# Delta rule by transition matrices, filters four heads to a matmul, gate with tokens on partitions, layer norm tile by tile

**Profiler page.** The page is one execution under the profiler, slowest core; times in us unless marked ns, Lnnn a source line. Parts: engine busy times, 40 slices in busy tenths (PEclk is TensorE's granted clock), DMA queues, the critical chain, the costliest instruction groups (busy, mean ns, idle before and its releaser), DMA issues.

```text
span 215.3 us, 5219 instructions; the slowest of 8 cores (207.3 to 215.3 us)
## 1 busy us (share of the span) xinstructions
PE 195.3 (91%) x2348; PEld 149.7 (70%) x2348; DVE 91.6 (43%) x201; ACT 72.4 (34%) x142; POOL 60.9 (28%) x31
## 2 busy tenths in 40 slices
PE   7699993968898999999999999998788999999991
PEld 5258762856685869767978755687665459989991
DVE  0089988822589301000010744518731342314334
ACT  2053175018511214710100811474125155215340
POOL 4045959099997000000000020000006370700000
PEclk9799999679985555555575599999999999999999
DMA  5999999961800000000003989900000405000001
GB/s 129 248 309 334 236 193 254 350 223 34 364 0 0 3 0 3 3 0 3 0 3 12 328 142 363 310 26 0 0 3 0 136 12 149 0 0 3 0 0 49
DMA packets 8835, 22.73 MB, mean 106 GB/s; under 512 B 1421, under 2 KB 6606, under 8 KB 8014
## 3 DMA queue, kind: packets, MB, share of 16 engines
q1 hardware_dynamic: 7998, 21.62, 34.4%
q10 hardware_dynamic: 816, 0.79, 1.4%
HBM read 22.14 MB, written 0.26 MB: 104 GB/s over the span
## 4 chain that ended last, share of the span: by engine, by line
PE 70%; DVE 16%; issue 5%; DMA 3%; ACT 3%; SPq 0%; DVEq 0%; ACTq 0%
PE psum L816 9%; PE psum L1196 5%; PE psum L1174 5%; PE psum L1237 5%; PE psum L692 5%; PE psum L798 4%; PE psum L919 4%; PE psum L848 4%; PE psum L917 4%; PE psum L1002 4%; DMA arena<-in_xT_dram 3%; DVE arena L1275 3%; PE psum L1245 2%; PE psum L947 2%; DVE psum L1340 2%
## 5 line engine op out<-in xcount | busy, mean ns | idle before, releaser
L392 POOL TENSOR_TENSOR arena<-arena 128x2048 f32<-128x2048 f32 (+2 forms) x15 | 41.2, 2749 | 12.8 <-DMA arena<-in_gW_dram 11.8
L692 PE MATMUL psum<-arena 128*128 128x256 f32 x90 | 27.3, 445 | 1.2 <-DVE arena L1251 1.2
L692 PEld LDWEIGHTS psum<-arena 128*128 128x128 f32 x90 | 19.5, 227 | 5.4 <-DVE arena L1251 1.2
L816 PE MATMUL psum<-arena 80*32 80x24 f32 x512 | 20.6, 246 | 0.0
L816 PEld LDWEIGHTS psum<-arena 80*32 80x32 f32 x512 | 19.7, 179 | 1.2 <-issue 0.5
L408 POOL TENSOR_SCALAR arena<-arena 128x512 f32<-128x512 f32 x1 | 1.6, 1565 | 54.6 <-DMA arena<-in_Wo_dram 54.6
L413 POOL TENSOR_SCALAR arena<-arena 128x1536 f32<-128x1536 int32 x3 | 12.3, 4084 | 11.2 <-DMA arena<-in_wdT_dram 6.6
L434 ACT ACT_TABLE_LOAD x11 | 14.1, 1283 | 2.4 <-issue 2.3
L479 ACT ACTIVATE arena<-psum 80x512 f32<-80x512 f32 x16 | 9.2, 593 | 16.4 <-PE psum L798 16.4
L798 PE MATMUL psum<-arena 128*80 128x128 f32 x64 | 12.5, 341 | 2.3 <-ACT arena L479 1.8
L703 PE MATMUL psum<-arena 128*128 128x512 f32 (+1 forms) x24 | 11.3, 608 | 2.1 <-DMA arena<-in_Wk_dram 1.9
(11 more groups left out here) (197 smaller groups left out, 311.7 us busy)
## 6 DMA issues: line engine op xcount, KB each, us to landing
arena<-in_gW_dram SPq DMA_DIRECT2D x5, 2048.0 KB, 14.9
arena<-in_taps_dram SPq DMA_DIRECT2D x2, 960.0 KB, 28.4
arena<-in_ctxT_dram SPq DMA_DIRECT2D x1, 1601.0 KB, 15.9
arena<-in_ctx_dram SPq DMA_DIRECT2D x1, 1536.0 KB
arena<-in_wgT_dram SPq DMA_DIRECT2D x1, 768.0 KB, 12.4
arena<-in_wuT_dram SPq DMA_DIRECT2D x1, 768.0 KB, 4.5
arena<-in_wdT_dram SPq DMA_DIRECT2D x1, 768.0 KB, 6.5
arena<-in_xT_dram SPq DMA_DIRECT2D x2, 256.0 KB, 6.3
```

The costliest lines, as they stand in the source:

```text
L392: pool.tensor_tensor(y, x, sl(w1_raw, 0, P, r0 + n * HF, (1, n * HF)), ALU.add).then_inc(w1_add, 1)
L692: pe.matmul(bank(into, 0, P, 0, (1, 2 * P)), warm[:, 0:P], warm, start=True, stop=True, skip_group_check=True)
L816: last = pe.matmul(bank(UNIT_BANK[f], BLK * h, BLK, j * FB * NF, (1, FB * NF)), sl(win, 0, WIN, c, (D, BLK)), sl(taps, 0, WIN, c * FB * NF ...
```

**Starting point.**

| | us |
|---|---|
| median of 3 runs (range) | 216.97 (215.97 to 217.24) |
| the profiled execution's own time | 217.07 |
| its span on the slowest core | 215.3 |
| TensorE matmul busy | 195.3 (91%) |
| TensorE weight load busy | 149.7 (70%) |
| VectorE busy | 91.6 (43%) |
| ScalarE busy | 72.4 (34%) |
| GpSimd busy | 60.9 (28%) |
| chain that ended last, by engine | PE 70%, DVE 16%, issue 5%, DMA 3%, ACT 3% |

**Reference program.**

```python
# one decoder layer; x (4, 512, 256), four heads of 64
q, k, v = (silu(dwconv4(x @ W)) for W in (Wq, Wk, Wv));  beta = sigmoid(x @ Wb)
# delta rule, chunks of the sequence, state S (64 x 64 per head):
T = inv(I + strict_lower(beta k k^T));  u = T (beta v);  w = T (beta k)
for chunk i:
    u_i = u0 - w_i @ S
    o_i = q_i @ S + incl_lower(q_i k_i^T) @ u_i
    S   = S + k_i^T @ u_i
paths = [fir3(v), fir15(v), fir64(v), o, v]            # depthwise filters
stats = mean, mean square, mean abs, norm of each path, per head
logits = gelu([x, stats] @ gW1 + gb1) @ gW2 + gb2;  probs = softmax(logits / tau), mixed with eps
o = rmsnorm(sum_p probs_p * paths_p) * norm_w
x = layernorm(x + o @ Wo)
x = layernorm(x + cross_attention(x, ctx))             # 1601 keys
x = layernorm(x + (silu(x @ wg) * (x @ wu)) @ wd)      # weights int / 127
```

**Modification.**

- The scan over chunks no longer goes through u. For each chunk a 64 x 64 matrix `I - w^T k` and a matrix `k^T u` are computed, all chunks together; the chain is then one product and one eviction per step, added into PSUM on top of `k^T u`. The output is `local @ u + (q - local w) @ S`.
- u and w of a head are made by one matmul with 128 columns (v and k stand side by side in `vk`).
- A filter matmul takes one channel index of all four heads: 128 stationary columns (4 heads x 32 blocks), 96 moving columns, of which each head's quarter is kept. It runs ahead of the chain; ScalarE and VectorE share the evictions.
- The filtered values go through eight DMAs from block form to tokens on partitions. Statistics, gate and mixture work on tokens on partitions; the turns into blocks fall away.
- The q filter and q norm move from VectorE to TensorE and ScalarE. GpSimd scales the keys, and adds the gate weights in pieces of 512.
- Mixture, output projection, first layer norm, turned x1 and queries are done tile by tile, and scores of tile 0 begin before tile 1 is normed. The fills are fewer.

```diff
-FILL = {"first keys": 4, "squares": (2, 2), "last values": 2, "joined halves": 2, "scan": {3: 3, 4: 1, 5: 3}, "statistics": 4,
-        "turned statistics": 1, "mixture": 10, "turned mixture": 2, "x1": 2, "turned x1": 1, "queries": 1}
+FILL = {"first keys": 4, "squares": (2, 2), "last values": 2, "statistics": 4, "turned statistics": 1, "mixture": 8, "x1": 2}
@@ sync
+            sp.wait_ge(fir_act, FGROUPS * 2)
+            sp.wait_ge(fir_dve, FGROUPS * 2)
+            for t in range(TQ):
+                for h in range(H):
+                    n = BLK // TQ
+                    sp.dma_start(sl(paths, 0, P, t * PT + h * PH, (1, NF * DV)),
+                                 sl(fir, BLK * h + n * t, n, 0, (NF * DV, FB), (1, NF * DV))).then_inc(fir_sent, 16)
@@ tensor
-                for j in range(FCH):
-                    for h in (2 * ct, 2 * ct + 1):
-                        c = h * DV + g * FCH + j
-                        last = pe.matmul(bank(UNIT_BANK[f], BLK * h, BLK, j * FB * NF, (1, FB * NF)),
-                                         sl(win, 0, WIN, c, (D, BLK)), sl(taps, 0, WIN, c * FB * NF, (1, FB * NF)),
+                    for i in range(FCH):
+                        d = f * FCH + i
+                        last = pe.matmul(bank(2 * (f % 2), 0, P, i * SLOT, (1, H * FB * NF)),
+                                         sl(win, 0, WIN, d, (DV, H * BLK)), sl(taps, 0, WIN, d * FB * NF, (DV * FB * NF, H), (1, FB * NF)),
...
+            filters(4)
+            pe.wait_ge(u_all_ready, NQ + 2)
+            for t in range(TW):
...
+                for h in range(H):
+                    last = pe.matmul(bank(4 + t, 0, P, h * 2 * DV, (1, 2 * DV)), sl(u_all, 0, P, (t * H + h) * P, (1, P)),
+                                     sl(vk, 0, P, uw_of(t, h, 0), (1, 2 * DV)), start=True, stop=True, skip_group_check=True)
+                last.then_inc(uw_mm, 1)
+            filters(1)
...
+            for n in range(1, STEPS - 1):
...
+                    last = pe.matmul(bank(i, p0, DV, at + ct * DV, (1, DV)), sl(uw, r0, C, uw_of(t, h, 1), (1, DV)),
+                                     sl(k_tok, r0, C, t * D + h * DV, (1, DV)), start=True, stop=True, skip_group_check=True)
+            last.then_inc(trans_mm, 1)
+            for n in range(STEPS - 1):
...
+                    last = pe.matmul(bank(i, p0, DV, at + ct * DV, (1, DV)), sl(k_tok, r0, C, t * D + h * DV, (1, DV)),
+                                     sl(uw, r0, C, uw_of(t, h, 0), (1, DV)), start=(n < G and ct == 0), stop=(n == 0),
...
+            def next_state(n):
+                pe.wait_ge(state_ready, n)
...
+                    last = pe.matmul(bank(i, p0, DV, at + ct * DV, (1, DV)), sl(m_t, p0, DV, ((n - 1) * CT + ct) * DV, (1, DV)),
+                                     sl(state(n), p0, DV, ct * DV, (1, DV)), start=False, stop=True, skip_group_check=True)
+                last.then_inc(chain_mm, 1)
...
+            next_state(1)
+            for n in (4, 6, 5, 7):
+                last = queries_less(n)
+            next_state(2)
+            sum_statistics(2)
+            next_state(3)
...
+            sum_statistics(4)
+            hidden_tokens(HM * CT)
...
+            turn_mix(0)
+            project_out(0)
+            keep_warm(3, FILL["x1"])
+            turn_x1(0)
+            turn_mix(1)
+            queries(0)
+            project_out(1)
+            scores(0, 0, 3)
+            turn_x1(1)
+            scores(0, 3, 1)
+            queries(1)
             scores(1, 0, 2)
@@ vector
-            for p in range(NPATH):
-                x = sl(PATHS[p], 0, P, 0, (DV, FB), (1, DV))
-                dve.tensor_tensor(x, x, sl(pr_blk, 0, P, p, (NPATH, FB), (0, DV)), ALU.mult).then_inc(mix_dve, 1)
-            for i, x in enumerate((PATHS[0], PATHS[1], o_blk, v_blk)):
-                dve.wait_ge(mix_dve, NPATH + i)
-                dve.tensor_tensor(mix, mix, x, ALU.add).then_inc(mix_dve, 1)
+            def scale_paths(t):
+                x = sl(paths, 0, P, t * PT, (DV, H * NPATH), (1, DV))
+                dve.tensor_tensor(x, x, sl(pr, 0, P, t * H * NPATH, (1, H * NPATH), (0, DV)), ALU.mult).then_inc(scaled, 1)
+            def add_paths(t):
+                dve.wait_ge(scaled, t + 1)
+                dve.tensor_reduce(sl(mix, 0, P, t * D, (DV, H), (1, DV)), sl(paths, 0, P, t * PT, (PH, H), (1, DV), (DV, NPATH)),
+                                  AX.X, ALU.add).then_inc(mixed, 1)
...
+            scale_paths(0)
+            add_paths(0)
+            sum_squares(0)
+            normalise(0)
...
+            scale_paths(1)
+            residual_1(0)
+            add_paths(1)
+            ln_scale(0, 0, own_x[0], own_x[0], x1_ready)
```

More of the change, by code:

```diff
@@ L49 @@
 W1_SLOTS = 2
+W1_ADDS = 7
 S_CTX = 1601
@@ L296, in load_w1, with fir_half, state, state_bank @@
                             dr(a["gW1"], (D + p * ROWS * P) * HF, (ROWS * HF, P), (1, ROWS * HF))).then_inc(w1_in[p], 16)
[L299 to L306, removed]
+        def fir_half(f, first):
+            return [(bank(2 * (f % 2), BLK * h, BLK, h * FB * NF, (1, FB), (FB, NF), (SLOT, FCH)),
+                     sl(fir, BLK * h, BLK, f * FCH, (NF * DV, FB), (DV, NF), (1, FCH))) for h in range(first, first + 2)]
+        def state(n):
+            return states[:, (n - 1) * CT * DV:n * CT * DV]
+        def state_bank(n):
+            return 6 + n % G, n // G * CT * DV
+        def trans_at(n):
+            return 4 + n % G, (n - 1) // 2 * CT * DV
+        def uw_of(t, h, w):
+            return t * H * 2 * DV + h * 2 * DV + w * DV
+        ON_BANK, WO_BANK, X1T_BANK, QK_BANK = (0, 4), (1, 5), (2, 6), (3, 7)
         FFN_BANK = (0, 1, 2, 4, 5, 6, 0, 1, 2, 3, 4, 5)
@@ L389, in sum_w1 @@
                         pool.wait_ge(w1_add, adds[0])
[L390 to L397, removed]
+                    for i in range(n):
+                        x = sl(w1_raw, 0, P, r0 + i * HF, (1, HF))
+                        y = x if n > 1 else sl(w1_part, 0, P, p * HF, (1, HF))
+                        pool.tensor_tensor(y, x, sl(w1_raw, 0, P, r0 + (n + i) * HF, (1, HF)), ALU.add).then_inc(w1_add, 1)
@@ L399, in _ @@
+                    adds[0] += n
+            pool.memset(scratch, 0.0).then_inc(made, 1)
+            pool.memset(eps_l2, L2_EPS).then_inc(made, 1)
+            pool.memset(u_all, 0.0).then_inc(made, 1)
+            pool.memset(st, 0.0).then_inc(made, 1)
             pool.wait_ge(s_par, 16)
             pool.wait_ge(s_const, 16)
-            for k in range(CONV_K):
-                pool.tensor_scalar(tap_diag[:, k * P:(k + 1) * P], ident, conv_w(3, CONV_K - 1 - k), None, ALU.mult
-                                   ).then_inc(diag_ready, 1)
@@ L404, in _ @@
-            for p in range(NPATH):
+            for n in DIAG:
+                for k in range(CONV_K):
+                    pool.tensor_scalar(diag(n, k), ident, conv_w(n, CONV_K - 1 - k), None, ALU.mult).then_inc(made, 1)
+            pool.tensor_tensor(eye2, consts[:, IDENT:IDENT + C], consts[:, IDENT + C:IDENT + 2 * C], ALU.add
+                               ).then_inc(made, 1)
+            pool.tensor_copy(sl(same_head, 0, P, 0, (DV, 2), (1, DV)), sl(consts, 0, P, HEADS, (1, 2), (0, DV))
+                             ).then_inc(made, 1)
@@ new lines, in _ @@
+            sum_w1(0)
+            sum_w1(1)
+            pool.wait_ge(s_step, 3)
+            for i in range(TW // 2):
+                pool.wait_ge(k_kept, i + 1)
+                pool.tensor_tensor(sl(vk, 0, P, uw_of(2 * i, 0, 1), (2 * DV, 2 * H), (1, DV)),
+                                   sl(k_tok, 0, P, 2 * i * D, (DV, 2 * H), (1, DV)),
+                                   sl(s2neg, 0, P, 2 * i * H, (1, 2 * H), (0, DV)), ALU.mult).then_inc(kb_ready, 1)
+            for p in range(2, NPATH):
@@ L485, in _ @@
                 act.activation(k_tok[:, i * 2 * D:(i + 1) * 2 * D], bank(4 + i, 0, P, 0, (1, 2 * D)), ACT.Copy).then_inc(k_kept, 1)
+            keep_win(0)
+            keep_win(1)
+            act.wait_ge(v_conv_mm, 1)
+            act.activation(conv_dst(3), bank(PROJ_BANK[3], 0, P, 0, (1, W)), ACT.Silu).then_inc(silu_done, 1)
+            keep_win(2)
+            keep_win(3)
+            act.wait_ge(q_conv_mm, 1)
+            act.activation(qT, bank(5, 0, P, 0, (1, CT * Q)), ACT.Silu).then_inc(q_silu, 1)
+            act.wait_ge(q_silu, 1)
+            act.activation(y_q, qT, ACT.Square).then_inc(q_squared, 1)
+            for w in range(4, 8):
+                keep_win(w)
             load_table(ACT.Sqrt)
@@ L514, in _ @@
                            ).then_inc(u_all_ready, 1)
[L515 to L528, removed]
-                act.activation(sqt[:, (j % 2) * 512:(j % 2 + 1) * 512], PATHS[p], ACT.Square).then_inc(sq_ready, 1)
@@ new lines, in _, with keep_state @@
+            keep_uw(0)
+            keep_uw(2)
+            keep_fir(6)
+            def keep_state(n):
+                act.wait_ge(chain_mm, n)
+                i, at = state_bank(n - 1)
```

(189 more changed lines are left out.)

768 lines of the change are left out of this document (276 added, 492 removed).

**Predicted.** TensorE was taken to set the time from the lane solve to the turned statistics, and to be full again after 166.0 us. The sum was 217 - 43 - 7 = 167 us, range 156 to 180.

**Outcome.** Faster: a run takes 7.8% less time than it did.

The changed kernel takes 200.97 us (median of 4 runs, 199.29 to 202.61) against 217.11 us before beside it: ratio 0.922, 95% interval 0.911 to 0.934. It is faster, by 16 us, where 50 were forecast. In some executions one die shows a lower granted clock and a longer time; the ratios and intervals here leave such executions out, the medians and ranges do not.

A forecast was written before the change was run, and what follows sets the result against it.

The forecast's parts named there:

- Joins to turned statistics: Lane solve's end at 37.8 us to turned statistics at 139.0: 58 us estimated for the 101 us, 43 saved.
- statistics to first scores: Between 139.0 and 166.0 us, 27 us before the change: about 7 us saved.
- scores and rest: From the scores on, after 166.0 us: TensorE full at full clock, 49 us, nothing changes.
- u and w together: Before the turned statistics: 16 products make u and w together, 4 to 7 us.
- 124 products of 64 columns: Before the turned statistics: some 124 products of 64 columns on TensorE, 10 to 19 us.
- the price of a merged filter: 64 filter products of 96 columns, at 80 ns per 24 columns: about 20 us at half clock, 10 at full.
- the tail behind the filters: Filtered values' trips through DMA and sums on VectorE, about 8 us, lie behind the filters and beside the short chain.
- 7 us from the tile order: Between 139.0 and 166.0 us: whole-width passes become two per tile, first tile's queries no longer wait for the second; about 7 saved.
- an unchanged rest: From the scores on, nothing changes.
- The way it might have been slower: Less filling keeps half clock through scores and rest; their 49 us double, 7 lost, near 223 us; slower by over 1%: 0.03.

**Why the direction was right and the size wrong.**

**The main cause.** The change gained 16 us because TensorE's stage from the joins of the triangular inverse to the end of scan or filters shrank from 80.4 to 54.2 us; against these 26 us stand a start of the stage 5 us later and 7 us more from the scores on. Within the stage u and w in one product per head cost 6.2 us in place of 19.8, the chain over chunks became one product per step, and fills went. Two of the change's parts were losses: with the filters put back to one head per product the kernel took 191.8 us, with the mixture and first layer norm put back to both tiles together 193.9 us, with both put back 181.6 us, against 201.0 us with neither and 217.9 us for the kernel before. So what remains is worth 36 us, and merged filters and tile order gave back 19. Nine fewer matmuls on zeros alone brought the old kernel from 217.9 to 212.9 us, so about 5 us of the 36 may be fills. How the rest divides between the transition matrices and u and w, the moved weight sums, and statistics with tokens on partitions was not separated by a run.

**Where the 34 us between 167 and 201 went.** Joins to turned statistics took 78.7 us where 58 were forecast (20.7 too many), statistics to first scores 26.5 where 20 were (6.5), scores and rest 56.1 where 49 were (7.1).

**Right: most small terms, and the stage in part.** The prediction had TensorE set the time between the lane solve and the statistics. That held until the last filter (TensorE was busy 49.5 of 54.2 us); behind it the chain goes through DMA and VectorE as well. It had u and w together at 4 to 7 us (measured 6.2), and 124 products of 64 columns at 10 to 19 us (six groups of 248 records, 10.6 us).

**Wrong: the price of a merged filter.** It was scaled from the 24 moving columns, 80 ns at half clock, to 96 columns: 20 us at half clock, 10 at full. A record was then to take 160 or 80 ns. It took 222 ns at half clock and 217 at full, and the filters 29.2 us. That the price follows the clock was not so even before the change: 64 narrow records took 2.51 us, 39 ns each, at full clock (59.68 us) and at half (81.35 us):

```profile
59.68 2.51 PE psum L816 x64
...
81.35 2.51 PE psum L816 x64
```

```profile
60.00:62.00 2.00, 2.00 (x60) 2.00 (x56) 1.96 (x3) 0.11 (x1) 1.86 (x2) 1.00 0.00 0
```

What grew fourfold besides the moving side was the stationary side, 32 columns to 128, and the runs point to it as the pace: at full clock a record took 110 ns with the 128 columns side by side, half of what it took with them 64 words apart, and nothing else in the product differed. At half clock it took 217 ns even side by side, above the 160 that the moving columns give, and other products with 128 stationary columns side by side took 213 ns there though they move 128 columns. Why four products of 32 stationary columns, 39 ns each and so about 160 ns together, cost less than one of 128 no run shows. The Trainium skill, "TensorE: Matmul & The Clock Gate", section "LDWEIGHTS (loading the stationary operand)", says that a load's time follows the number of its columns, not the contraction, at about columns / 1.2 ns; that is 107 ns for 128 as an estimate from that page. By that rule the 110 ns at full clock agrees; the 217 ns at half clock are twice it, and there the measurement decides.

**Wrong: the tail behind the filters.** Sending the filtered values and summing them, about 8 us, was put beside a short chain. From the last filter at 97.0 us to the turned statistics at 116.5 us pass 19.5 us. The send is in the chain that ended last (DMA issues from 97.86 us, landing until 106.99 us, then sums), but with the eight sends moved ahead of the filters' end the kernel was at most some 2 us faster, within the noise, and the tail's median over the cores fell from 20.2 to 18.0 us: state copies, outputs, weight sums and hidden products on TensorE take nearly as long, and ScalarE's squares wait behind the state copies. Two paths of nearly the same length lay there, and the estimate had neither at its length. Also, the first join product began at 42.8 us, not 37.8: the windows stand ahead of it, and their copies on ScalarE wait behind the work of the query norm, a table load of 1.28 us among it.

**Wrong: 7 us from the tile order, and an unchanged rest.** From turned statistics to first scores the change took 26.5 us, against 27.0 before. The first tile's mixture was normed 5.8 us after the probabilities, not 9.5, but then its layer norm stood behind the second tile's addition of paths (2.27 us on VectorE), its queries behind the second tile's turn, and TensorE, busy 5.1 us of the 10 from 130 to 140 us, was at half clock from 135 to 145 us. The scores took 16.2 us in place of 12.9, with the second tile's norm, turn and a table load of 1.28 us between them. After the scores it lost 4 us more: one scaling of the second layer norm took 3.30 us in place of 0.41, as it met GpSimd's scaling of weights, and TensorE's clock fell to half behind it, from 172 us. With both tiles together the first scores came 24.4 us after the statistics, the scores took 12.7 us, no scaling on VectorE took over 0.42 us, and the time fell by 7 us. The 4 us after the scores belong to this meeting: it happened on all eight cores of the changed kernel (3.2 to 4.0 us each); on three cores of two other runs with the tile order kept it did not, and there the rest took 36.6 to 36.9 us, as before the change. The other 3 us, ahead of the scores' end, were not divided between the order and the clock.

**What remained.** With both parts put back the kernel still took 181.6 us, 15 more than forecast. The turned statistics came at 105.96 us in that run and the first scores 24.2 us later, where the forecast has 95.8 and 20; no run undid the late start, and of the tail behind the filters only the send was moved.

**The way it might have been slower** was a clock at half through the scores and the rest. It came in two short stretches after the statistics, not throughout.

**What to carry to other kernels.**

When several small matmuls are merged, price the merged shape from a record with as many stationary columns and the same spacing, not from the moving columns alone, and look in the trace whether the old price follows the clock before halving it: here four products of 32 stationary columns cost about 160 ns and one of 128 cost 222. Splitting a stage in two pipelined tiles can lose when the second tile's work stands in front of the first tile's on an engine that works in written order, and a moved GpSimd instruction may land on a VectorE instruction it never met before. Before taking a wait off the critical path, look for the second path that ends at nearly the same time.

**What the runs showed of the hardware.**

A filter record with 128 stationary fp32 columns 64 words apart took 217 to 222 ns at either clock; with the columns side by side it took 217 ns at 1.2 GHz and 110 ns at 2.4 GHz. A narrow one, 32 stationary columns 256 words apart and 24 moving, took 39 ns at either clock. The stretch of filters from 67.8 to 82.0 us was granted 1.2 GHz throughout while TensorE's matmul and weight load showed no gap.

VectorE and GpSimd in the changed kernel, each engine's own timeline:

```profile
169.19 3.30 DVE L1487 TENSOR_SCALAR arena<-arena 128x256 f32<-128x256 f32 x1
```

```profile
168.26 4.08 POOL L437 TENSOR_SCALAR arena<-arena 128x1536 f32<-128x1536 int32 x1 [4.76 <-DMA arena<-in_wdT_dram]
```

The VectorE instruction, 0.41 us elsewhere, ended at 172.49 us, 0.15 us after GpSimd's at 172.34. On all eight cores GpSimd's began first, by 0.2 to 1.0 us, and VectorE's ended 0.14 to 0.15 us after it. The Trainium skill, "SBUF — State Buffer", section "Who interferes with whom", says that such a `tensor_scalar` can take a port pair shared with GpSimd, and that whoever comes first holds it for the whole instruction. By that rule the later one waits for the earlier one's end; the trace agrees. Where VectorE came first by 0.2 us, on one core of the run whose filter columns lay side by side (163.45 and 163.66 us), it kept its 0.41 us and GpSimd's took 4.15 us, 0.07 longer.
